# Moving the one-time loads of a two-layer decoder from ScalarE's DMA queue to SyncE's

### Which function is being tuned?

```python
x = _layernorm(x + _L0_attn_ref(x, ...))            # 16 heads of 16, rope, softmax
x = _layernorm(x + _L0_xattn_ref(x, ctx, ctx, ...)) # gated (mLSTM) mixing with the context, 8 heads
x = _layernorm(x + _L0_ffn_ref(x, ...))             # ternary weights: mean |w|, round, clip; w_gate, w_up, w_down
x = _layernorm(x + _L1_attn_ref(x, ...))            # w_qkv1, w_proj1
x = _layernorm(x + _L1_xattn_ref(x, ctx, ctx, ...)) # wq, wk, wv, proj, biases
x = _layernorm(x + _L1_ffn_ref(x, ...))             # relu, W1, W2
```

### What does the change do?

Two steps of the setup lane, "raws" and "tables", are done by SyncE in place of ScalarE, and the filling of the slots goes with "raws". SyncE's string gets two more digits 4: "raws" stands directly behind "first", "tables" behind the four steps (two stores, two stacks) of lane 0. The wait of the raw loads for qkv_loaded goes. ScalarE's string loses its first two digits 4; all other orders are the same.

```diff
-    "first": "sp", "raws": "act", "tables": "act", ...
+    "first": "sp", "raws": "sp", "tables": "sp", ...
 TURNS:
     "act":
-        "4401200001111322433000...
+        "01200001111322433000...
     "sp":
-        "4330022110000111414022212303...
+        "443300221100004111414022212303...
@@ block.sync
+                elif name == "raws":
+                    sp.wait_ge(set_pool, 2)
+                    load(slots_set, *[(heads_dram[L][:, :, 3].rearrange("j e r u t -> r (j e) (u t)"), last_rows) for L in range(LANES)])
+                    load(raw_loaded, (raw[2]..., kt_major(w_down)), (raw[0]..., kt_major(w_gate)), (W_1[:, :, :], kt_major(w_up)))
+                elif name == "tables":
+                    load(rows_loaded, (row_b[:, :, :], rows...to_broadcast([P, 7, DIM])))
+                    load(staged_in, (staged[0]..., kt_major(w_qkv1)[:, :, 0:2 * DIM]),
+                         *[(staged[n]..., kt_major(w)) for n, w in ((1, wq), (2, wk))])
@@ block.scalar
-            act.wait_ge(set_pool, 2)
-            load(slots_set, *[(heads_dram[L][:, :, 3]..., last_rows) for L in range(LANES)])
             act.wait_ge(set_pool, 4 + LANES)
 ...
-                if name == "raws":
-                    act.wait_ge(qkv_loaded, 16)
-                    load(raw_loaded, ...)
-                elif name == "tables":
-                    load(rows_loaded, ...)
-                    load(staged_in, ...)
-                elif name == "permute":
+                if name == "permute":
                     act.wait_ge(staged_in, 48)
```

More of the change, by code:

```diff
@@ L49 @@
     "down1": "pe dve act",
-    "first": "sp", "raws": "act", "tables": "act", "weights": "sp", "masks": "dve", "permute": "act", "sums": "pe dve", "scales": "dve", "ternary": "dve",
+    "first": "sp", "raws": "sp", "tables": "sp", "weights": "sp", "masks": "dve", "permute": "act", "sums": "pe dve", "scales": "dve", "ternary": "dve",
 }
@@ L182 @@
     "act": (
[L183 to L196, removed]
+        "0120000111132243300022010000030001101131111111012012202202210220001001012222011030112011020310333203"
@@ new lines @@
+        "3101333303102310010312222113222213321120133333203012320230000022303000232030203102323011031111131111"
+        "1332311122212232102210222020000020220030230323333133012333111311003300110001331110021000203221232212"
+        "2121112122113231311322122333023332233003000223022200003003312033331100333101110113003011121302221002"
+        "2012212201220211131203103202110213333003233132203130222123100131032331121233133321121223022300003132"
+        "0020003102223030113301103111001113010313311213222221012222022020000300222000330233323330123333011013"
@@ new lines @@
+        "3001111100011121330000013022322221222221211211121112213212232331333033303322030000220230002030333033"
+        "1300331101101131133000111321002221202021221020122321333301120103320332302101133103220121020310212231"
+        "2332213113233302121211133220003020000300023030023213001321110311311301113132331122221012212002000202"
+        "0210200002230322333330233303210130000300011111120111031022313223223122322212111211122111113201323332"
+        "2203333302330030002030222300032130333303303331101011111131101200010022122010120222231111110223320101"
@@ L197 @@
+        "3203310333021332031032210013022211231223133121122133302002002320200332000320123302112130020113110311"
+        "3011133011133331113020002220020203020002202223203332203333320233300213321133011131011031112102221222"
+        "222122312333313233311332323122232332233333113"),
     "dve": (
@@ L212 @@
     "sp": (
[L213 to L216, removed]
+        "4433002211000041114140222123033312243300001011144001222200012333310111223201223003311200000133223111"
+        "1102323222301233332132330000111101222200010013233301112322001223032100000133321231111102322223230133"
+        "3321332300000111101222200001233133011210322012023200000133331212121301113322220123333331232300001111"
+        "01020202210013333012113022231223333210323213"),
 }
@@ L639, in _ @@
                     first()
+                elif name == "raws":
+                    sp.wait_ge(set_pool, 2)
+                    load(slots_set, *[(heads_dram[L][:, :, 3].rearrange("j e r u t -> r (j e) (u t)"), last_rows) for L in range(LANES)])
+                    load(raw_loaded, (raw[2].rearrange("p (k n) -> p k n", k=IT), kt_major(w_down)),
+                         (raw[0].rearrange("p (k n) -> p k n", k=KT), kt_major(w_gate)), (W_1[:, :, :], kt_major(w_up)))
+                elif name == "tables":
+                    load(rows_loaded, (row_b[:, :, :], rows.rearrange("(a n) d -> a n d", a=1).to_broadcast([P, 7, DIM])))
+                    load(staged_in, (staged[0].rearrange("p (k n) -> p k n", k=KT), kt_major(w_qkv1)[:, :, 0:2 * DIM]),
+                         *[(staged[n].rearrange("p (k n) -> p k n", k=KT), kt_major(w)) for n, w in ((1, wq), (2, wk))])
                 elif name == "weights":
@@ L957, in _ @@
             nc.scalar.preload_act_table_set("natural_log_exp_and_others")
-            def load(done, *pairs):
-                for dst, src in pairs:
-                    act.dma_start(dst, src).then_inc(done, 16)
-            act.wait_ge(set_pool, 2)
-            load(slots_set, *[(heads_dram[L][:, :, 3].rearrange("j e r u t -> r (j e) (u t)"), last_rows) for L in range(LANES)])
             act.wait_ge(set_pool, 4 + LANES)
@@ L976, in _ @@
                 it, name, L, occ, unit = step
-                if name == "raws":
-                    act.wait_ge(qkv_loaded, 16)
-                    load(raw_loaded, (raw[2].rearrange("p (k n) -> p k n", k=IT), kt_major(w_down)),
-                         (raw[0].rearrange("p (k n) -> p k n", k=KT), kt_major(w_gate)), (W_1[:, :, :], kt_major(w_up)))
-                elif name == "tables":
-                    load(rows_loaded, (row_b[:, :, :], rows.rearrange("(a n) d -> a n d", a=1).to_broadcast([P, 7, DIM])))
-                    load(staged_in, (staged[0].rearrange("p (k n) -> p k n", k=KT), kt_major(w_qkv1)[:, :, 0:2 * DIM]),
-                         *[(staged[n].rearrange("p (k n) -> p k n", k=KT), kt_major(w)) for n, w in ((1, wq), (2, wk))])
-                elif name == "permute":
+                if name == "permute":
                     act.wait_ge(staged_in, 48)
```

### What did one profiled run look like?

How to read it: one execution, slowest core, us unless ns; L and a number is a source line. 1 busy time by engine, 2 the same in 40 slices (tenths; PEclk the granted TensorE clock), 3 DMA queues, 4 the chain that set the end, 5 groups by cost and what they waited for, 6 DMA issues and landing times. The chain is left out here.

```text
span 1594.0 us, 31275 instructions
## 1 busy us (share of the span) xinstructions
PE 1478.0 (93%) x12244; PEld 961.6 (60%) x12266; DVE 1146.6 (72%) x2007; ACT 985.3 (62%) x1749; POOL 289.3 (18%) x277
## 2 busy tenths in 40 slices
PE   6889999999998998999999998999999999999998
PEld 3555656566675664656766565555676656565657
DVE  3987989856468797865656789876655789986642
ACT  1477666765657755585465865765645686666662
POOL 5121110122221110102222111102122221011010
PEclk8999999999999998999999999999999999999999
DMA  7420243433322112343341121334333202143310
GB/s 252 144 74 28 61 123 111 137 95 108 102 72 61 46 62 59 118 123 106 88 119 54 28 60 30 101 114 116 111 96 93 68 15 67 41 131 109 107 38 30
DMA packets 142721, 139.49 MB, mean 88 GB/s; under 512 B 12914, under 2 KB 128370, under 8 KB 142578
## 3 DMA queue, kind: packets, MB, share of 16 engines
q1 hardware_dynamic: 139714, 131.34, 28.8%
q10 hardware_dynamic: 2864, 6.16, 1.2%
HBM read 68.91 MB, written 42.99 MB: 70 GB/s over the span
## 5 line engine op out<-in xcount | busy, mean ns | idle before, releaser
L1198 DVE TENSOR_REDUCE nm<-psum 128x4 f16<-128x1024 f32 x384 | 453.7, 1223 | 114.4 <-PE psum L785 113.3
L1025 ACT ACTIVATE PB<-psum 128x1024 f32<-128x1024 f32 x288 | 287.5, 1023 | 96.6 <-PE psum L804 94.7
L822 PE MATMUL psum<-PB,V 128*32 128x256 f32 x2304 | 204.7, 385 | 8.8 <-ACT PB L1025 5.1
L1357 POOL TENSOR_TENSOR YX<-YX 128x512 f32<-128x512 f32 x48 | 60.9, 1269 | 598.1 <-ACT YX L1034 598.0
L785 PE MATMUL psum<-QK 48*128 48x256 f16 x1536 | 134.3, 274 | 30.7 <-DMA QK<-heads_dram 10.3
L804 PE MATMUL psum<-QK 49*128 49x256 f16 x1536 | 138.1, 274 | 8.7 <-DVE nm L1198 3.7
L1363 POOL TENSOR_TENSOR XO<-XO,row_b 128x512 f32<-128x512 f32 x80 | 102.5, 1287 | 171.8 <-ACT YX L997 171.8
L688 PE MATMUL psum<-cst 128*128 128x256 f32 x360 | 115.8, 426 | 9.0 <-DMA cst<-in_consts 3.2
L785 PEld LDWEIGHTS psum<-QK 48*128 48x128 f16 x1536 | 57.3, 94 | 102.3 <-issue 52.1
L943 PE MATMUL psum<-YX,W 128*128 128x256 f32 x512 | 118.9, 385 | 0.1
L951 PE MATMUL psum<-W,PB 128*128 128x256 f32 x512 | 117.8, 384 | 0.0
(11 more groups left out here) (172 smaller groups left out, 2702.9 us busy)
## 6 DMA issues: line engine op xcount, KB each, us to landing
QK<-heads_dram SPq DMA_DIRECT2D x96, 512.0 KB, 3.9
heads_dram<-U SPq DMA_DIRECT2D x288, 128.0 KB, 2.0
YX<-U SPq DMA_DIRECT2D x192, 128.0 KB, 3.4
XO<-in_x SPq DMA_DIRECT2D x16, 256.0 KB, 4.2
YX<-in_ctx SPq DMA_DIRECT2D x16, 256.0 KB, 3.6
out<-XO SPq DMA_DIRECT2D x16, 256.0 KB, 2.5
W<-in_w SPq DMA_DIRECT2D x2, 1024.0 KB, 7.0
heads_dram<-PB ACTq DMA_DIRECT2D x4, 256.0 KB, 8.9
```

The source lines that it names most:

```text
L822: ins = pe.matmul(b[SLOT * j:SLOT * j + SLOT, at:at + TOK], value(L, t, e, u), src, start=(t == 0), stop=(t == TT - 1))
L1025: act.activation(weights_of(L, unit), b[:, 0:1024], ACT.Exp, scale=HD ** -0.5)\
L1198: dve.tensor_reduce(nm[L][:, :, :, unit].rearrange("p t e -> p e t"), b[:, 0:1024].rearrange("p (e t k) -> p e t k", e=2, t=TT), AX.X, ALU ...
```

### How fast was the old version?

| what | value |
|---|---|
| time, median of 3 (lowest, highest) | 1601.11 us (1593.27, 1602.95) |
| profiled execution: time, span | 1596.03 us, 1594.0 us |
| TensorE busy | 1478.0 us, 93% |
| VectorE busy | 1146.6 us, 72% |
| ScalarE busy | 985.3 us, 62% |
| GpSimd busy | 289.3 us, 18% |
| granted TensorE clock, mean | 0.986 |
| DMA, mean of the 16 engines, slice 1 of 40 (39.9 us each) | 7 tenths busy, 252 GB/s |

### What did the forecast say?

TensorE was taken as the bound over the span (93% busy), but at the head it waits on ScalarE. 11.9 us idle plus 1.9 clock, about 13.8, less 1: gain 13, from 1601.1 to 1588 us, range 1580 to 1599.

### What happened to the run time?

Run time stayed within half a per cent, down by 0.35%.

Thirteen executions of each kernel: 1589.0 us median with the change (1585.61 to 1596.57), 1595.86 us before (1591.86 to 1602.95). The ratio is 0.9965, 95% interval 0.9952 to 0.9978: faster by 0.35%, 5.6 us of 1596, where 13 us were forecast. The difference of the two medians is 6.9 us. The profiled execution has a span of 1586.4 us, 7.6 us shorter than before.

What follows compares the result with a forecast made beforehand.

Steps and rivals of the forecast that it cites:

- TensorE's first idle time, 11.91 us, is ScalarE's issuing: At the head: TensorE waits 11.91 us for ScalarE's lane 0 copy, held by ten DMA issues from 4.41 to 19.9 us.
- 13.8 us gained at the head: First 60 us: rope matmuls start at 8.69 us, not 20.60 (11.9 us), and most of 1.9 us of clock returns.
- Lane 0's stack just in time: Before the first QK^T: stack issued near 28 us, landing near 32, wanted at 34.5 us, so no wait.
- 1 us off: Allowance of 1 us taken from the head's 13.8 us for later stores, stack, rows and tables, leaving a gain of 13.
- The way to the other side: SyncE's single queue delays tables and lane 1's stack; ScalarE's permutation starves TensorE some 17 us: 1604 us; no own chance given.
- a gain made at the head is kept: Whole span: TensorE is 93% busy with its queue in fixed order, so what it gains at the head should stay gained.

### Why was the prediction right in its direction and half missed in its size?

The main cause of the outcome: taking eleven DMA issues off ScalarE (four fills, three raw weights, the rows, three tables) frees its first copy and gives TensorE's head some 15 us, and the same one-time loads, now needed sooner than they can land, take back over 6 of them. The fillers ahead of the sums matmul start 15.74 us earlier (45.43 to 29.69 us), the first QK^T matmul 9.09 us earlier (48.33 to 39.24), the span ends 7.6 us earlier, and the median time falls by 6.9 us, 0.35% by the ratio.

That 1588 us were forecast and 1589.0 measured is luck. The forecast took 13 us off 1601.1, the median of three executions; thirteen gave 1595.86. A start 5.2 us too high and a gain about 6 us too large cancelled. The forecast ratio, 0.992, lies outside the measured interval of 0.9952 to 0.9978.

- *TensorE's first idle time, 11.91 us, is ScalarE's issuing.* Right, but for the count: ten DMAs were said, and the rows show eleven. The copy starts at 6.42 us in place of 19.95. With all loads on SyncE's queue and ScalarE alone held by twelve unread copies until 20.28 us, the kernel took 1597.43 us, ratio 1.0014 to the kernel before (0.9999 to 1.0030): the gain was gone. The Trainium skill, "DMA: Bandwidth & Descriptors", section "Issuing engines are not separate DMA queues", says that such transfers run on the same 16 engines whoever starts them, and that several issuers save only the time on the sequencer, usually small beside the transfer. The held run agrees with the first part: with ScalarE busy, the other queue brought nothing. The time saved was not small here: the eleven issues held ScalarE for 15.5 us, and the three raw weights took 11.0 to 14.1 us each from issue to landing.
- *13.8 us gained at the head, 11.9 of idle time and 1.9 of clock.* Right and a little low. The first rope matmuls take 1.88 us in place of 3.78, and the short matmuls behind them are shorter too, so that the second group of rope matmuls comes 2.59 us behind the first in place of 5.25. The first group starts 13.07 us earlier, not 11.9. Most of that surplus is six fillers that took 1.85 us in place of 2.77, at a granted clock of 1.00 in both; they took between 1.61 and 2.77 us over the eight profiles, whatever was changed, so it is not shown to come from the change. By the fillers ahead of the sums the head had 15.74 us.
- *Lane 0's stack just in time, about 32 us, and 1 us off for all that follows.* This term failed. The stack (the reload of lane 0's q and k) was issued at 29.45 us, near the 28 of the forecast. What the sum left out stands one step earlier in TensorE's fixed order: the sums matmul needs VectorE's mean magnitudes of the raw weights. In the kernel before, VectorE reached them at 39.4 us with w_up long in; now it was ready at 23.7, stood 4.57 us for w_up, and its 6.7 us of reductions held TensorE for 4.74 us. Behind that idle time the granted clock was 0.50, and the next eight matmuls took 3.76 us, not 1.97. The "1 us off" measured 6.65 us (15.74 less 9.09). In the changed kernel with only the raw loads moved behind lane 0's stack, w_up was in at 39.97 us, this wait grew from 4.74 to 15.43 us, and the kernel took 1599.44 us (ratio 1.0015, 0.9995 to 1.0035): the landing of the raw weights is what it waits for. The landing time of w_up, about 27 us, was in the prediction, and was held against the wrong consumer.
- *Was that wait the one thing to remove?* No. With the means taken from a weight that is in early, the wait at the sums vanished, and TensorE stood 4.58 us at the first QK^T for lane 0's stack (ratio 0.9961, the change 0.9965; the profiled execution was 6.5 us above the median, so the 4.58 us need not be typical). With the raw loads moved behind that stack as well, the first QK^T came at 33.45 us with no wait, and TensorE then stood 7.55 us for lane 1's stack (ratio 0.9967). The same edit of the means on the kernel before gave 0.9999. The reading that fits all of them, argued and not shown by a run with fewer bytes, is that the traffic stays: in the changed kernel the 16 DMA engines were 0.85 to 1.04 busy in every 5 us from 5 to 40 us, and whichever user stands behind the large loads waits. In the kernel before, ScalarE's long hold hid this by making everybody else late.
- *The way to the other side: tables and lane 1's stack late, ScalarE stuck at the permutation, 1604 us.* It did not come about in the changed kernel. The last table was in at 41.5 us, not near 36, but ScalarE had itself been held up by the sums until 39.98 and waited only 1.51 us, off the path. A part of it came about in an experiment: with the means early and the raw loads moved behind lane 0's stack, a head start of 14.9 us at the first QK^T was 5.1 us at lane 0's first result, and TensorE's wait for lane 1's stack was 7.55 us of the loss.

The gain at the first QK^T, 9.09 us, became 8.3 us at lane 0's first result and 7.6 at the end. That a gain made at the head is kept was nearly right; the drift of 1.5 us is well inside the spread of one kernel's executions (1585.61 to 1596.57 us), and its cause was not looked for. Not tried, and left open: fewer bytes ahead of the lanes, the raw weights' reductions one by one as each lands, and the four fills (1 MB in all), which every kernel issues ahead of the raw weights. The fills are a rival for part of w_up's late landing. With the raw loads moved behind lane 0's stack, nothing but the constants, the first tiles, w_qkv and the fills had been issued by 20 us, and still the DMA engines were 0.72 busy from 15 to 20 us, at only 89 GB/s. In the changed kernel they were 1.01 busy from 11.7 to 16.8 us at 120 GB/s, against 372 GB/s in the 3 us before. How much of the waits in single profiles is chance is open too, since the four fills held their queue for anything from 2.24 to 7.25 us.

### What carries over to other kernels?

When a change frees an engine early, list every later step that it pulls forward and put each one's latest landing beside its new start, in the order of the frozen queue, not only the one that was critical. Where transfers fill the DMA engines over the stretch, as here, expect that moving a load behind another only picks who waits: moving the raw weights behind lane 0's stack gave ratios of 0.9967 with the early means and 1.0015 with the true ones, no better than the 0.9965 of the change. An engine that issues DMAs ahead of its first compute step pays for them with its own start, here from 4.41 to 19.9 us: look for a queue with nothing to do, and then ask what stands behind the loads there.

### What did the runs show of the hardware that was not expected?

- One and the same load can hold its queue for very different times. The changed kernel's w_gate, 1 MB, held SyncE's queue for 5.04 us at 11.7 us, with the DMA engines 1.01 busy over it; with the raw loads moved behind lane 0's stacks it held it for 0.57 us at 26.6 us, with the engines 0.65 busy. The busy share alone doesn't set this: in the changed kernel the rows' load, 896 KB, held the queue for only 0.43 us at 30.94 us, with the engines 1.02 busy. What does is not shown. The four fills took 2.24, 2.92, 6.26, 6.60 and 7.25 us in five runs on SyncE's queue. From SyncE's queue in the changed kernel:

```profile
6.44 2.24 SPq L601 DMA_DIRECT2D heads_dram<-PB  x4
8.72 2.96 SPq L601 DMA_DIRECT2D W_gu<-in_w_down  x1
11.72 5.04 SPq L601 DMA_DIRECT2D W<-in_w_gate  x1
```

- Idle time of TensorE cost more than its length here. A wait of 4.74 us left the granted clock at 0.50, and eight matmuls behind it took 1.79 us more than at the full clock. The Trainium skill, "TensorE: Matmul & The Clock Gate", section "Part 1: The HAM clock gate", names 1.2 GHz for an idle and 2.4 GHz for a busy array; the rows agree, four 128x512 matmuls taking 3.78 us at a granted clock of 0.50 and 1.88 us at 1.00.
- A copy by ScalarE of 128x1024 f32 between SBUF tiles, each waiting for the last, took 1.085 us (13.02 us for twelve), so that an engine can be held for a chosen time with little error.
